# One input queue with the images first, more dummy products, and a new place for the token transposes

### What does this kernel compute?

```python
mu = x.mean(axis=1, keepdims=True)
var = ((x - mu) ** 2).mean(axis=1, keepdims=True)
xn = (x - mu) / jnp.sqrt(var + 1e-06) * ln_g[None, :, None, None] + ln_b[None, :, None, None]
patches = ...                                          # 8x8 windows
q = jnp.einsum('bgihw,goi->bgohw', xg, wq)             # queries
o = conv_general_dilated(gq, off_w1, ...)              # 6x6 taps, stride 4
o = gelu(o + off_b1)
offsets = tanh(einsum('bchw,oc->bohw', o, off_w2)) * 4 # where keys are sampled
...                                                    # bias MLP over the positions, attention, slots
```

### Which lines change?

All loads that ScalarE's queue issued go to SyncE's queue: the weights for the queries third, behind both images, and the two single columns fifth and sixth, behind the operands for the bias. The first run of dummy products has 16 instead of 10, the one ahead of `offsets()` 3 instead of 4. On TensorE `tokens(0)` stands behind `queries(1)`.

```diff
             def _(sp):
                 sp.dma_start(xs[:, 0:TILES], x[0].rearrange("t p d -> p t d")).then_inc(g.x_loaded, 16)
                 sp.dma_start(xs[:, TILES:TT], x[1].rearrange("t p d -> p t d")).then_inc(g.x1_loaded, 16)
+                sp.dma_start(cols[:, 0:FOR_QUERIES], small[:, 0:FOR_QUERIES]).then_inc(g.early, 16)
                 sp.dma_start(cols[:, FOR_QUERIES:FOR_BIAS], small[:, FOR_QUERIES:FOR_BIAS]).then_inc(g.for_bias, 16)
+                for column, name in ((b2_col, "cpb_b2"), (w3_col, "cpb_w3")):
+                    lo, hi = COLS[name]
+                    sp.dma_start(column[:], small[0:1, lo:hi].rearrange("o p -> p o")).then_inc(g.columns_got, 16)
                 sp.dma_start(cols[:, FOR_BIAS:FOR_SAMPLES], small[:, FOR_BIAS:FOR_SAMPLES]).then_inc(g.for_samples, 16)
...
-                act.dma_start(cols[:, 0:FOR_QUERIES], small[:, 0:FOR_QUERIES]).then_inc(g.early, 16)
-                for column, name in ((b2_col, "cpb_b2"), (w3_col, "cpb_w3")):
-                    lo, hi = COLS[name]
-                    act.dma_start(column[:], small[0:1, lo:hi].rearrange("o p -> p o")).then_inc(g.columns_got, 16)
                 load_table(ACT.Gelu, 0)
...
                 pe.wait_ge(g.blank_done, 1)
-                keep_clock(10)
+                keep_clock(16)
                 pe.wait_ge(g.early, 16)
                 normed_channels(0)
                 normed_channels(1)
                 queries(0)
+                queries(1)
                 tokens(0)
-                queries(1)
                 tokens(1)
-                keep_clock(4)
+                keep_clock(3)
                 offsets()
```

### What does the profiler show before the change?

How to read it: one execution, slowest core, us unless ns; L and a number is a source line. 1 busy time by engine, 2 the same in 40 slices (tenths; PEclk the granted TensorE clock), 3 DMA queues, 4 the chain that set the end, 5 groups by cost and what they waited for, 6 DMA issues and landing times.

```text
span 201.4 us, 2978 instructions; the slowest of 8 cores (199.5 to 201.4 us)
## 1 busy us (share of the span) xinstructions
PE 186.7 (93%) x1096; PEld 149.8 (74%) x1096; DVE 99.7 (49%) x204; ACT 94.9 (47%) x188; POOL 70.1 (35%) x72
## 2 busy tenths in 40 slices
PE   7269699999999999899999998999999999999994
PEld 5035445646458768798898887899899988889994
DVE  0246873467753996666334459359540332211261
ACT  2045896766713897522237155778410333122230
POOL 2112339947600004727355031031550543345500
PEclk9999999999999999999999999999999999999999
DMA  5997000000043000000000000000000000000001
GB/s 61 239 294 262 2 0 5 2 0 0 3 101 107 0 0 3 2 0 0 3 0 2 2 3 0 0 0 3 0 26 29 0 0 0 3 0 0 0 3 52
DMA packets 4350, 6.08 MB, mean 30 GB/s; under 512 B 496, under 2 KB 3696, under 8 KB 4336
## 3 DMA queue, kind: packets, MB, share of 16 engines
q1 hardware_dynamic: 3904, 5.68, 9.6%
q10 hardware_dynamic: 432, 0.22, 1.1%
HBM read 5.37 MB, written 0.52 MB: 29 GB/s over the span
## 4 chain that ended last, share of the span: by engine, by line
PE 83%; DVE 6%; DMA 4%; ACT 3%; issue 2%; POOL 0%; SPq 0%; DVEq 0%; ACTq 0%
PE bank L1223 59%; PE bank L1344 7%; DMA xs<-x 4%; PE bank L1355 2%; PE bank L1442 2%; PE bank L1451 2%; PE bank L1432 1%; PE bank L1333 1%; PE bank L1249 1%; PE bank L1389 1%; DVE col_max L667 1%; PE bank L1504 1%; PE bank L1286 1%; ACT dispT L1010 1%; PE bank L1364 1%
## 5 line engine op out<-in xcount | busy, mean ns | idle before, releaser
L335 POOL TENSOR_TENSOR hidden_lo<-h_f,hidden_hi 128x512 fp32r<-128x512 f32 x32 | 41.4, 1294 | 86.8 <-DVE hidden_hi L722 86.8
L1049 ACT ACTIVATE h_f<-bank,col_rec 128x512 f32<-128x512 f32 x32 | 21.8, 689 | 53.0 <-PE bank L1223 51.4
L722 DVE CAST hidden_hi<-h_f 128x512 fp32r<-128x512 f32 x32 | 21.5, 673 | 49.1 <-ACT h_f L1049 49.1
L1223 PE MATMUL bank<-comb_hi,hidden_hi 128*128 128x256 f32 x128 | 36.9, 288 | 0.7 <-issue 0.7
L1223 PE MATMUL bank<-comb_lo,hidden_hi 128*128 128x256 f32 x128 | 36.2, 283 | 0.0
L1223 PE MATMUL bank<-comb_hi,hidden_lo 128*128 128x256 f32 x128 | 36.1, 282 | 0.0
L1223 PE MATMUL bank<-z_hi,disp_hi 128*128 128x512 f32 x64 | 25.8, 403 | 0.4 <-issue 0.4
L1223 PEld LDWEIGHTS bank<-comb_hi,hidden_hi 128*128 128x128 f32 x128 | 24.4, 191 | 1.1 <-POOL hidden_lo L335 0.9
L1223 PE MATMUL bank<-z_lo,disp_hi 128*128 128x512 f32 x64 | 25.2, 393 | 0.0
L1223 PE MATMUL bank<-z_hi,disp_lo 128*128 128x512 f32 x64 | 25.1, 393 | 0.0
L1223 PEld LDWEIGHTS bank<-comb_hi,hidden_lo 128*128 128x128 f32 x128 | 24.4, 191 | 0.2
(11 more groups left out here) (166 smaller groups left out, 342.6 us busy)
## 6 DMA issues: line engine op xcount, KB each, us to landing
w_in<-w SPq DMA_DIRECT2D x2, 1024.0 KB, 10.0
logits<-slot_embeds SPq DMA_DIRECT2D x1, 1024.0 KB, 12.9
small_operands<-small SPq DMA_DIRECT2D x1, 539.5 KB, 9.9
small_operands<-small SPq DMA_DIRECT2D x1, 521.5 KB, 11.7
xs<-x SPq DMA_DIRECT2D x2, 256.0 KB, 7.6
out<-xs SPq DMA_DIRECT2D x4, 128.0 KB, 1.7
small_operands<-small SPq DMA_DIRECT2D x1, 385.0 KB, 11.9
small_operands<-small ACTq DMA_DIRECT2D x1, 212.5 KB, 6.2
```

Source lines behind the costliest of these rows:

```text
L335: pool.tensor_tensor(lo, h_f[:, i % 2], hi.bitcast(F32), ALU.subtract).then_inc(g.h_lo_ready, 1)
L722: dve.tensor_copy(h_p[s % 2][0][:, fh * BANK:(fh + 1) * BANK], h_f[:, i % 2]).then_inc(g.h_hi_ready, 1)
L1049: act.activation(h_f[:, i % 2], ring_bank("up", p, i)[:], ACT.Gelu, scale=col_rec[:, p, i // 2:i // 2 + 1])\
L1223: last = pe.matmul(ps, stationary[u], moving[v], start=first and i == 0 and j == 0, stop=final and i == len(steps) - 1 and j == len(TERMS) ...
```

### How long did it take before?

| | |
|---|---|
| time, median of 3 | 203.17 us |
| the profiled execution's own time | 203.29 us |
| its span, slowest core (3) | 201.4 us |
| spans of the cores | 199.5 (core 4) to 201.4 us |
| TensorE busy | 186.7 us, 93% |
| VectorE, ScalarE, GpSimd busy | 49%, 47%, 35% |
| chain that ended last, TensorE's share | 83% |
| weights for the queries, from issue to landing | 6.2 us |

### What was expected?

TensorE was taken to bound the kernel from about 24 us on, after a chain of image load, normalization and transposes. Earlier loads (1.6 us), or 3.4 us with the clock up, gave about 2.7 us: 200.5 us, range 199.1 to 202.3.

### Did it help?

New time over old: 0.9834, so faster.

The changed kernel takes 199.8 us against 203.19 us; the ratio is 0.9834, 95% interval 0.981 to 0.9857. The median is over all four executions, while the ratio and all mean spans here leave out executions that ran long, such as the fourth of this kernel (218.24 us, its cores 4 to 7 at a granted clock of 0.83 to 0.86; the other three took 199.59 to 200.0 us). The profiled execution took 200.0 us; its slowest core spans 198.2 us where before it was 201.4. The gain is on every core, 3.7 us on average (mean span of the eight cores 196.7 us, before 200.4).

A forecast was written before the change was run, and what follows sets the result against it.

The forecast's parts named there:

- The place of the loads: Loads before the transposes: images get the bandwidth first; at the slow clock the offset product at 17.4, 1.6 us gained.
- The clock adds to that: TensorE's start: sixteen dummies shrink the 4.91 us idle to about one; with the clock up 3.4 us gained, two chances in three.
- the forecast for the high clock: First transposes to offset product: blocks cost 0.65 us, ScalarE and VectorE take over the chain, offset product near 15.6.
- the forecast for the low clock: First transposes to offset product: start 9.8, six blocks of 1.1 us, three dummies about 1.0, offset product at 17.4.
- The second image at about 7.7 us: Image loads: second image lands at about 7.7 us instead of 9.80, normalized tokens from about 9.0 us.
- Weights at 9 to 10 us, start 1.3 us earlier: Start of the transposes: weights, now loaded third, land at 9 to 10 us and gate them; start 9.8 us, before 11.04.
- Order of the transposes: TensorE before the first offset product: second queries follow without a wait, both token transposes (about 2.1 us) stay ahead; no separate gain.
- Nearly all carries to the end: From the offset product on: nearly all of about 2.7 us gained reaches the end, since TensorE is packed from there.
- The way to the other side: Strongest adverse case: weights, third in one queue, land at 12 us with the clock down; time 203.9 us.
- the forecast's own blocks: Work between first transposes and offset product, counted as six blocks of 1.1 us each at the slow clock, 0.65 if high.

### Why was the prediction right, and where it was wrong?

**The outcome.** The forecast was 200.5 us (199.1 to 202.3), faster by over 0.3% with 0.86; measured are 199.8 against 203.2 us. Direction and size hold; but the size is a sum of a term that came out at twice its forecast and one that came out near nothing, so that it fits so well is partly luck.

**Main cause.** The place of the loads. With the weights for the queries and the two single columns moved behind the images in SyncE's queue, and TensorE's program as it was, the kernel took 199.9 us: 3.3 of the 3.4 us, where the forecast had put 1.6 on this. TensorE's changes alone took it to 202.4 us. Within the loads at least half is the weights: in the changed kernel with only these back on ScalarE's queue the images came at 6.7 and 7.9 us instead of 3.9 and 5.2, and the kernel took 201.6 us, 1.8 of the 2.6 us that all the loads are worth there; the other 0.8 us came when the columns stood behind the weights as well. (By the ratios, each taken against the kernel before in its own series, the shares are 1.3 and 1.2 us.) How the weights hold the images back is read from the queues' counts, not tried by itself: while both queues had work, SyncE's moved 1.4 to 1.9 packets for one of ScalarE's, and a packet of the weights held a DMA engine two to four times as long as one of the images (on core 3, the slowest before, 277 ns against 124; on the others 194 to 264 against 57 to 74). With no other queue at work a packet of the images took 48 ns. The images, 512 packets of 1 KB, shared the engines with slower packets that nobody needed before the images were normalized.

**The step that failed: "The clock adds to that".** Of the 2.7 us expected, the clock that sixteen dummies keep up was to bring 1.1 over the 1.6 of the loads. The clock did come up: eight transposes take 1.10 us after, where four took 1.09 before, and from the first transposes to the offset product it is 5.6 us where the forecast for the high clock had 5.8 (9.8 to 15.6). But with ten dummies instead of sixteen the changed kernel took 199.7 us with the same mean span of the cores, and with the loads moved and nothing changed on TensorE 199.9 us. There the mean span is 0.5 us longer, so TensorE's changes together are worth 0.1 us of the time and 0.5 us of the mean, not 1.1. The idle stretch that the forecast set against the dummies, 4.91 us, was itself made by the late images; with the loads moved alone TensorE waits 2.14 us on core 3, its clock is high again by 11.6 us, and the way to the offset product is 6.9 us instead of 8.0 before, where the forecast for the low clock had 7.6. Most of one cause had been counted as two. With the loads left as they were, sixteen dummies do raise the first transposes (0.67 us for four instead of 1.09), but TensorE then waits for the second image, and on seven of the eight cores all eight queries took 2.30 us, at the low clock. The dummies themselves were forecast to end near 8.8 us at 0.46 us each; they ended between 6.7 and 8.3.

**The second image at about 7.7 us.** Mis-sized: it was there by 4.8 to 6.0 us. This is the main reason why the loads brought twice their 1.6 us. The forecast gave no working for the 7.7; bytes alone (212.5 KB less ahead) say too little here, as the packets of these 212.5 KB took engine time of two to four packets of the images each.

**Weights at 9 to 10 us, start 1.3 us earlier.** They landed between 7.2 and 8.9 us over the cores, and the start moved from 10.1 to 8.3 us on average, 1.8 us, and from 11.04 to 8.87 us between the slowest cores. That the weights would now gate the transposes is right on five cores, core 0 with its chain of waits among them, which begins with their 7.11 us; on cores 1, 2 and 4 they were there before the dummies were through.

**Order of the transposes.** The forecast gave it no price of its own, and beside sixteen dummies it has none: with the old order back the way from the first transposes to the offset product is 5.7 us instead of 5.6 and the mean span the same. Only with both the order and the ten dummies back is the mean span 0.5 us longer.

**"Nearly all carries to the end".** Right on most cores, not on the one that sets the time. The offset product came 4.2 us earlier in the mean over the cores and the mean span is 3.7 us shorter; between the slowest cores it came 4.6 us earlier (19.05 and 14.47 us), of which 3.2 us are left at the end. About 1.0 us of that is lost to the low clock, as told under the last heading of this section. A smaller loss is on all cores looked at. On core 3 every TensorE row up to the second image's logit transposes (118.37 us before) stands 5.55 us earlier after, and from the next of these transposes on 5.26 us earlier. Between them a VectorE cast and a GpSimd subtraction overlap differently. Before:

```profile
118.49 1.28 POOL L335 TENSOR_TENSOR hidden_lo<-h_f,hidden_hi 128x512 fp32r<-128x512 f32 x1 [8.27 <-DVE hidden_hi L722]
...
119.35 0.70 DVE L722 CAST hidden_hi<-h_f 128x512 fp32r<-128x512 f32 x1 [0.94 <-ACT h_f L1049]
...
122.64 0.63 PE L1432 MATMUL bank<-small_operands,logits 128*128 128x128 f32 x4 [0.44 <-ACT dispT L1010]
```

And after:

```profile
113.21 1.28 POOL L339 TENSOR_TENSOR hidden_lo<-h_f,hidden_hi 128x512 fp32r<-128x512 f32 x1 [8.54 <-DVE hidden_hi L726]
...
113.80 0.98 DVE L726 CAST hidden_hi<-h_f 128x512 fp32r<-128x512 f32 x1 [0.67 <-ACT h_f L1053]
...
117.38 0.63 PE L1432 MATMUL bank<-small_operands,logits 128*128 128x128 f32 x4 [0.72 <-ACT dispT L1014]
```

In both, the cast ends 0.28 or 0.29 us after GpSimd's operation does (120.05 after 119.77, 114.78 after 114.49), so it took 0.98 instead of 0.70 us, and TensorE's wait behind it grew from 0.44 to 0.72. Cores 0 to 2 show the same: 0.69 or 0.70 us before, 0.97 to 0.99 after. The Trainium skill, "SBUF — State Buffer", section "SBUF: two separate sides", says that VectorE and GpSimd share a pair of ports which one instruction holds to its end; both rows agree with that, though no run here took the overlap away. Why GpSimd's operation came 0.27 us later against TensorE was not followed up.

**The way to the other side** (weights landing at 12 us, 203.9 us, by the forecast's own blocks rather 203.7) did not happen; the latest weights landed at 8.9 us.

**What sets the end now.** In the profiled execution the slowest core, core 0, began the offset product 0.6 us after the mean, and then met the low clock. TensorE's next products there, and the same stretch by engines, with the granted clock third from the end (0.50 is the level of 1.2 GHz, 1.00 that of 2.4 GHz):

```profile
16.82 1.97 PE L1275 MATMUL bank<-off_exp,small_operands 128*128 128x256 f32 x4 [1.42 <-DVE off_exp L486]
...
18.00:20.00 2.00, 2.00 (x6) 1.54 (x6) 1.38 (x4) 1.28 (x3) 0.98 (x1) 0.50 0.49 194
```

On the seven other cores the first of these takes 1.13 us. The bias chunks begin 7.0 us after the offset product on core 0 and 6.1 us after it elsewhere. Core 5 began the offset product as late as core 0 (14.53 us), did not meet the low clock and ends 1.0 us before it. In the two other executions of 199.6 us the slowest core also shows a granted clock of 0.991.

The profiles of the experiments say where to look. These products ran slow, in 1.31 to 2.08 us, only where the loads were moved and there were sixteen dummies: on one core of the changed kernel, on four with the old order, on two with the columns back on ScalarE's queue, 7 of 24 cores. With ten dummies, or with the weights on ScalarE's queue, they took 1.13 us on each of 40 cores. So the sixteen dummies may well cost at this place what they bring before, which would fit that they bring nothing to the end. With one profile of each kernel and no run made for it, this is not shown.

### What carries over to other kernels?

Before pricing an engine's idle time and the clock it costs, ask what lies behind the idle time: here the late images made the wait, the wait made the low clock, and taking away the cause took away most of both, so the second remedy brought 0.1 us of the time. Two DMA queues shared the engines here by packets (1.4 to 1.9 to one), and not by which load was needed first; a load that the chain needs first should not stand beside a load of slow packets in another queue, but ahead of it in the same one. Price a load from the time that one of its packets holds an engine as well as from its kilobytes; the queues' rows in a short window give that time, and it has to be read on several cores, as it differed here by up to two times between cores of one execution.

### What did the runs show of the hardware?

- Packets of similar size differ in the time they hold a DMA engine. With both queues at work from 2.5 to 5 us before the change, a packet of the weights (1.7 KB) took 194 to 277 ns over the eight cores and a packet of the images (1 KB) 57 to 124 ns; the images alone, after the change, took 46 to 50 ns from 2.5 to 3.5 us. On core 3 the weights alone behind the images still took 277 ns. The images are contiguous in memory, the weights are 1.7 KB pieces of long rows and are the first read of their array. Which of these makes them slow was not tried.
- From 2.5 to 5 us the engines of one core moved 0.26 MB (core 3) to 0.47 MB before the change, with two queues at work, and 0.48 to 0.64 MB after it, with one.
- The TensorE clock was not low for a fixed stretch. With the same ten dummies at the start, the granted clock was 0.50 on core 0 before the change from 10 to 16 us, after 5.09 us of idle TensorE; with the loads moved alone it was 0.50 on core 3 from 9 to 11 us, after 2.14 us of idle. For core 3 before the change the trace lists 1.00 throughout, although four transposes take 1.09 us there as on core 0; so this text reads the clock from durations, and the granted clock where the trace has its fall.
- 256 packets of 4 bytes cost little engine time (9 ns each), but behind the weights in ScalarE's queue they went with a second image 0.7 us later and 0.8 us more of the whole.
